# A four-layer graph network kernel: in layer 3, squares summed on ScalarE, and scan, Newton steps and exponentials placed elsewhere in the turn

### What does this kernel compute?

```python
x = concat([nodes[snd], nodes[rcv], edg], -1)
q = x @ Wq + bq
h = _layer_norm(relu(x @ W0 + b0), g0, beta0)
h = _layer_norm(relu(h @ W1 + b1), g1, beta1)
logits = relu(h @ Wf + bf)
m = segment_max(logits, rcv)
e = exp(logits - m[rcv])
w = e / segment_sum(e, rcv)[rcv]
out = leaky_relu(segment_sum(q * w, rcv))
```

### Which lines change?

Squares: each window's square is an activation of its own, 128 x 64, that also gives the sum of its row (`accum_out`), so two reductions on DVE fall away and ACT has eight squares a turn in place of two. The negated peaks of the edges (`minus_peaks_of_edges`) move from DVE to ACT and their PSUM place from bank 3 to bank 7, which `second` also writes. On DVE the reduction and the scan (`peaks`) go to the start of the turn, their short steps between the four masks of `one_hots`; the Newton steps go between the four accumulations of `add_sums`. The variance steps use lags 3 and 5 in place of 3 and 6. On ACT the exponentials (lag 7 in place of 8) stand ahead of `mlp_copy1`. On PE `peaks_of_edges` (lag 7 in place of 8) follows `add_rows` and `mlp_turn1`; `sums` has lag 8 in place of 9, `turn_logits` lag 6 in place of 7. The same MLP functions serve `mlp_nodes`.

```diff
-def mlp_square0(a, k, two, m):
-    s = k.s
+def mlp_square0(a, k, dev, g):
+
+    s, m = k.s, dev.m0 + g.n
     after(a, s.first_done, m + 1)
-    after(a, s.ss_done[0], m)
-    hc = k.bank[5 + two].rearrange("p (g d) -> p g d", g=G)[:, :, D:2 * D]
-    a.activation(k.sq0[:], hc, ACT.Square).then_inc(s.sq_done[0], 1)
-
-
-def mlp_sums0(v, k, m):
-    s = k.s
-    after(v, s.sq_done[0], m + 1)
-    v.tensor_reduce(k.ss[:, 0], k.sq0[:], AX, ALU.add).then_inc(s.ss_done[0], 1)
-
-
-def mlp_sums1(v, k, two, m):
-    s = k.s
-    after(v, s.sq_done[1], m + 1)
-    v.tensor_reduce(k.ss[:, 1], k.sq1[:, two], AX, ALU.add).then_inc(s.ss_done[1], 1)
+    after(a, s.var_done, dev.n0 + g.n - 1)
+    hc = k.bank[5 + g.two].rearrange("p (g d) -> p g d", g=G)[:, :, D:2 * D]
+    for i in range(G):
+        last = a.activation(k.sq0[:, i, :], hc[:, i, :], ACT.Square, accum_out=k.ss[:, g.two, 0, i:i + 1])
+    last.then_inc(s.sq_done[0], 1)
...
-        link = Links(v, s.newton_link, 3)
-        link.run(n)
-        link(v.tensor_tensor(k.yy[:], k.guess[:], k.guess[:], ALU.mult))
-        link(v.scalar_tensor_tensor(k.yy[:], k.yy[:], -0.5, k.var[:], ALU.mult, ALU.mult))
-        link(v.scalar_tensor_tensor(k.rstd[:], k.yy[:], 1.5, k.guess[:], ALU.add, ALU.mult))
-        link.end()
-
-
-def mlp_t(v, k, two, m):
-    s = k.s
+        v.tensor_tensor(k.yy[:], k.guess[:], k.guess[:], ALU.mult).then_inc(s.newton_link, 1)
+        yield
+        after(v, s.newton_link, 3 * n + 1)
+        v.scalar_tensor_tensor(k.zz[:], k.yy[:], -0.5, k.var[:], ALU.mult, ALU.mult).then_inc(s.newton_link, 1)
+        yield
+        after(v, s.newton_link, 3 * n + 2)
+        v.scalar_tensor_tensor(k.rstd[:], k.zz[:], 1.5, k.guess[:], ALU.add, ALU.mult).then_inc(s.newton_link, 1)
+        yield
+
+
+def mlp_t(v, k, dev, g):
+    s, m, two = k.s, dev.m0 + g.n, g.two
     after(v, s.first_done, m + 1)
+    after(v, s.newton_link, 3 * (dev.n0 + g.n + 1))
     after(v, s.hT_p_done[1], m)
...
-def mlp_square1(a, k, two, m):
-
-    s = k.s
+def mlp_square1(a, k, dev, g):
+
+    s, m = k.s, dev.m0 + g.n
     after(a, s.second_done, m + 1)
-    after(a, s.ss_done[1], m - 1)
+    after(a, s.var_done, dev.n0 + g.n + 1)
     after(a, s.logit_done, m - 1)
-    a.activation(k.dots[:, two], second_p(k)[:, :, D], ACT.Copy)
-    a.activation(k.sq1[:, two], second_p(k)[:, :, 0:D], ACT.Square).then_inc(s.sq_done[1], 1)
-
-
-def mlp_logit(v, k, two, out, m):
-
-    s = k.s
+    a.activation(k.dots[:, g.two], second_p(k)[:, :, D], ACT.Copy)
+    for i in range(G):
+        last = a.activation(k.sq1[:, i, :], second_p(k)[:, i, 0:D], ACT.Square, accum_out=k.ss[:, g.two, 1, i:i + 1])
+    last.then_inc(s.sq_done[1], 1)
+
+
+def mlp_logit(v, k, dev, g, out):
+
+    s, m, two = k.s, dev.m0 + g.n, g.two
     after(v, s.sq_done[1], m + 1)
+    after(v, s.newton_link, 3 * (dev.n0 + g.n + 3))
...
-    me_p = bank[3][:, 3 * P:3 * P + G]
-    dev = Deviations(k, first, first + 3)
+    me_p = bank[7][:, 3 * P:3 * P + G]
+    dev = Deviations(k, first, first + 2)
...
+            def minus_peaks_of_edges(g):
+                after(a, s.me_done, g.c + 1)
+                after(a, s.ph_done, g.c - 1)
+                a.activation(k.nme[:, g.two], me_p, ACT.Copy, scale=-1.0).then_inc(s.nme_done, 1)
+
             mlp_pipelined(a, z, [
-                ((2,), lambda g: mlp_copy0(a, k, first + g.n)), ((5,), lambda g: mlp_square1(a, k, g.two, first + g.n)),
-                ((7,), mask_logits),
+                ((2,), lambda g: mlp_copy0(a, k, first + g.n)), ((5,), lambda g: mlp_square1(a, k, dev, g)),
+                ((6,), mask_logits), ((7,), minus_peaks_of_edges), ((7,), exp_logits),
                 ((4,), lambda g: mlp_copy1(a, k, first + g.n)),
-                ((0,), copy_one_hots), ((2,), lambda g: mlp_square0(a, k, g.two, first + g.n)), ((8,), exp_logits),
-                ((8,), exp_peaks)])
+                ((0,), copy_one_hots), ((2,), lambda g: mlp_square0(a, k, dev, g)), ((7,), exp_peaks)])
...
-                after(pe, s.nme_done, g.c, alone=True)
+                after(pe, s.sq_done[1], first + (min(g.n + 3, z.NG) if isinstance(g.n, int) else g.n + 3), alone=True)
...
-                after(pe, s.nme_done, g.c + 1, alone=True)
...
+            def second(g):
+                after(pe, s.nme_done, g.c - 2, alone=True)
+                mlp_second(pe, k, first + g.n)
+
             mlp_pipelined(pe, z, [
-                ((1,), load_blocks), ((9,), sums), ((8,), peaks_of_edges), ((1,), add_rows),
-                ((4,), lambda g: mlp_turn1(pe, k, first + g.n, first + z.NG)),
-                ((0,), turn_one_hots), ((2,), lambda g: mlp_first(pe, k, g.two, first + g.n)), ((7,), turn_logits),
-                ((1,), turn_rows), ((4,), lambda g: mlp_second(pe, k, first + g.n))])
+                ((1,), load_blocks), ((8,), sums), ((1,), add_rows),
+                ((4,), lambda g: mlp_turn1(pe, k, first + g.n, first + z.NG)), ((7,), peaks_of_edges),
+                ((0,), turn_one_hots), ((6,), turn_logits), ((2,), lambda g: mlp_first(pe, k, g.two, first + g.n)),
+                ((1,), turn_rows), ((4,), second)])
...
+            def one_hots_and_peaks(new, old):
+
+                if new:
+                    after(v, s.win_loaded[new.at], loaded(new))
+                    v.tensor_tensor(k.lo[:, new.two], k.win[:, new.at, :, 1], k.b128[:, ds(new.n * G, G)],
+                                    ALU.subtract).then_inc(s.lo_done, 1)
+                if old:
+                    after(v, s.ehT_done, old.c + 1)
+                    v.tensor_reduce(k.ms[:, old.two], mx_p, AX, ALU.max).then_inc(s.ms_done, 1)
+                    steps = peak_steps(old)
+                if new:
+                    after(v, s.lo_done, new.c + 1)
+                    after(v, s.eh_done, new.c - R2 + 1)
+                for i in range(G):
+                    if new:
+                        mask = v.tensor_scalar(k.neg[:, new.at, i, :], k.iotab[:], k.lo[:, new.two, i:i + 1], NEG,
+                                               ALU.not_equal, ALU.mult)
+                    if old and i < 3:
+                        next(steps)
+                if new:
+                    mask.then_inc(s.neg_done, 1)
+
+            def peak_steps(g):
+                after(v, s.cc_done, g.c - 1)
+                after(v, s.ms_done, g.c + 1)
+                before, now = k.peak[:, ds(g.n * G, G)], k.peak[:, ds(g.n * G + 1, G)]
+                fresh = k.fresh[:, ds(g.n * G, G)]
+                v.tensor_tensor_scan(now, fresh, k.ms[:, g.two], k.peak[:, ds(g.n * G, 1)], ALU.add, ALU.max
+                                     ).then_inc(s.now_done, 1)
+                yield
...
+            def sums_and_newton(old, g0, g1):
+                if old:
+                    after(v, s.cc_done, old.c + 1)
+                    after(v, s.s_done, old.c + 1)
+                    nodes = [k.acc[:, ds(b, 1), :].rearrange("p a d -> p (a d)") for b in blocks]
+                steps = dev.newton(v, g0, g1) if g0 or g1 else None
+                for i in range(G):
+                    if old:
+                        after(v, s.sum_link, old.c * G + i)
+                        v.scalar_tensor_tensor(nodes[i + 1], nodes[i], k.cc[:, old.two, i:i + 1], sum_p[:, i, :],
+                                               ALU.mult, ALU.add).then_inc(s.sum_link, 1)
+                    if steps and i < 3:
+                        next(steps)
 
             mlp_pipelined(v, z, [
-                ((0,), one_hots), ((3,), lambda g: mlp_sums0(v, k, first + g.n)),
-                ((6,), lambda g: mlp_sums1(v, k, g.two, first + g.n)), ((3, 6), lambda g0, g1: dev.variances(v, g0, g1)),
-                ((1,), add_gathered), ((8,), minus_peaks_of_edges), ((9,), load_blocks), ((9,), add_sums),
-                ((3, 6), lambda g0, g1: dev.newton(v, g0, g1)), ((3,), lambda g: mlp_t(v, k, g.two, first + g.n)),
-                ((6,), lambda g: mlp_logit(v, k, g.two, k.e[:, g.at], first + g.n)), ((7,), peaks)])
+                ((0, 7), one_hots_and_peaks), ((3, 5), lambda g0, g1: dev.variances(v, g0, g1)), ((8,), load_blocks),
+                ((1,), add_gathered), ((8, 3, 5), sums_and_newton), ((3,), lambda g: mlp_t(v, k, dev, g)),
+                ((5,), lambda g: mlp_logit(v, k, dev, g, k.e[:, g.at]))])
```

More of the change, by code:

```diff
@@ L1071, in turn @@
     def turn(self, g0, g1):
-        return self.n0 + (g0.n if g0 else g1.n + 3)
+        return self.n0 + (g0.n if g0 else g1.n + 2)
     def variances(self, v, g0, g1):
@@ L1076, in variances @@
         if g0:
-            after(v, s.ss_done[0], self.m0 + g0.n + 1)
+            after(v, s.sq_done[0], self.m0 + g0.n + 1)
         if g1:
-            after(v, s.ss_done[1], self.m0 + g1.n + 1)
-        v.tensor_scalar(k.var[:], k.ss[:], 1.0 / D, EPS_MLP, ALU.mult, ALU.add).then_inc(s.var_done, 1)
+            after(v, s.sq_done[1], self.m0 + g1.n + 1)
```

(44 more changed lines are left out.)

### What does the profiler show before the change?

How to read it: one execution, slowest core, us unless ns; L and a number is a source line. 1 busy time by engine, 2 the same in 40 slices (tenths; PEclk the granted TensorE clock), 3 DMA queues, 4 the chain that set the end, 5 groups by cost and what they waited for, 6 DMA issues and landing times. The chain is left out here.

```text
span 16002.1 us, 296513 instructions
## 1 busy us (share of the span) xinstructions
PE 8515.2 (53%) x49436; PEld 7455.5 (47%) x49437; DVE 9891.0 (62%) x37607; ACT 4445.9 (28%) x17066; POOL 9255.8 (58%) x9200
## 2 busy tenths in 40 slices
PE   1000000577777734444477788888888883333334
PEld 1000000477777734444467566666666663333333
DVE  9999996577777743333356666666666665444441
ACT  1022221355555511111100344444444441000001
POOL 0177777666666647777700355555555553777771
PEclk9999999888888855555589888888888885555555
DMA  0000000111111311111133111111111112111112
GB/s 16 11 15 14 15 15 14 26 29 29 29 29 29 28 29 34 34 34 34 33 82 92 49 31 32 32 32 32 31 32 32 32 32 31 27 28 27 28 27 23
DMA packets 1531813, 492.02 MB, mean 31 GB/s; under 512 B 1300270, under 2 KB 1419878, under 8 KB 1531470
## 3 DMA queue, kind: packets, MB, share of 16 engines
q0 software_dynamic: 279040, 306.31, 9.3%
q1 hardware_dynamic: 1252430, 182.60, 7.6%
HBM read 393.00 MB, written 98.20 MB: 31 GB/s over the span
## 5 line engine op out<-in xcount | busy, mean ns | idle before, releaser
L548 POOL DMA_INDIRECT recd_dram<-rec,pos_st x1680 | 1701.2, 1013 | 1209.7 <-ACT pos_st L471 696.5
L595 POOL DMA_INDIRECT rows<-xl_dram,win x1760 | 1676.3, 952 | 989.3 <-DMA win<-recd_dram 513.1
L804 POOL DMA_INDIRECT recs_dram<-rows,place x1760 | 1729.6, 983 | 713.4 <-issue 511.7
L958 POOL DMA_INDIRECT rows<-h_dram,win x1760 | 1667.3, 947 | 729.2 <-issue 535.0
L1192 POOL DMA_INDIRECT rows<-a_dram,win x1760 | 1697.8, 965 | 492.1 <-issue 484.6
L651 PE MATMUL bank<-identb,shared 128*128 128x128 bf16 x1760 | 192.5, 240 | 3010.4 <-DVE shared L729 3007.6
L971 PE MATMUL bank<-rows,ph 128*128 128x64 f32 x3520 | 853.6, 424 | 1531.9 <-DMA rows<-h_dram,win 1531.9
L1087 POOL TENSOR_TENSOR guess<-var,half 128x8 f32<-128x8 f32 x471 | 782.7, 1662 | 1471.4 <-DVE var L1080 1471.3
L651 PEld LDWEIGHTS bank<-identb,shared 128*128 128x128 bf16 x1760 | 119.6, 105 | 3034.5 <-issue 3032.9
L971 PEld LDWEIGHTS bank<-rows,ph 128*128 128x128 f32 x3520 | 783.9, 328 | 1601.6 <-issue 1601.6
L987 DVE TENSOR_SCALAR ph<-iota,lo,win 128x128 f32<-128x128 f32 x1760 | 506.1, 350 | 885.0 <-PE bank L971 884.9
(11 more groups left out here) (257 smaller groups left out, 25397.5 us busy)
## 6 DMA issues: line engine op xcount, KB each, us to landing
win<-recd_dram SPq DMA_DIRECT2D x5280, 10.5 KB, 1.7
shared<-recs_dram SPq DMA_DIRECT2D x520, 134.0 KB, 2.1
rows<-xl_dram,win POOLq DMA_INDIRECT x1760
recs_dram<-rows,place POOLq DMA_INDIRECT x1760
rows<-a_dram,win POOLq DMA_INDIRECT x1760
win<-recs_dram SPq DMA_DIRECT2D x1760, 1.5 KB
rows<-h_dram,win POOLq DMA_INDIRECT x1760
recd_dram<-rec,pos_st POOLq DMA_INDIRECT x1680
```

Of the source, the lines that this page charges most:

```text
L548: pool.indirect_dma_start(k.recd_dram, bass.IndirectOffsetOnAxis(ap=k.pos_st[:, half, c:c + 1].bitcast(U32), axis=0), k.rec[:, half, c, :] ...
L595: pool.indirect_dma_start(k.rows[:, g.at, i, columns], None, k.xl_dram, bass.IndirectOffsetOnAxis(ap=k.win[:, g.at, i, 0:1].bitcast(U32), ...
L804: pool.indirect_dma_start(k.recs_dram, bass.IndirectOffsetOnAxis(ap=k.place[:, g.at, i:i + 1].bitcast(U32), axis=0), k.rows[:, g.at, i, 0: ...
L958: pool.indirect_dma_start(k.rows[:, g.at, i, 0:D], None, table, bass.IndirectOffsetOnAxis(ap=k.win[:, g.at, i, 0:1].bitcast(U32), axis=0)) ...
```

### What were the times without the change?

| | |
|---|---|
| time, median of 3 runs | 16019.66 us (16000.08 to 16032.69) |
| profiled execution | 16004.08 us, its span 16002.1 us |
| busy over the whole span | PE 53%, DVE 62%, ACT 28%, POOL 58% |
| gathers of `mlp_edges` | first 9041.7 us, last 13288.9 us from the start, 1760 (four for each group) |
| granted TensorE clock between 9100 and 13200 us | 0.85 |

### What happened to the run time?

The kernel now needs 3.5% less time.

The changed kernel takes 15453.59 us (median of 3 runs, 15452.12 to 15454.6) against 16019.66 us before: a ratio of 0.9649, 95% interval 0.963 to 0.9668, or 566 us less. The forecast was 15,580 us.

What follows compares the result with a forecast made beforehand. The edge pipeline was taken as a ring of waits around TensorE. Waits of 1.58 us less 0.45 given back, net 1.1 us over 440 turns, save about 490 us, shaded to 440: 15,580 us, range 15,380 to 15,830.

Steps and rivals of the forecast that it cites:

- a ring: Edge pipeline, 9.76 us a turn: waits around TensorE, busy 7.9 us a turn, which waits for exponentials and scan.
- Both TensorE waits should go, 1.58 us: TensorE's waits for exponentials ahead of the sums, 0.80 us a turn, and for the scan ahead of the peaks, 0.78, both vanish.
- The give-back of 0.45 us: Negated peaks, exponentials and second copy in line on ScalarE before TensorE's second matmul: about 2.1 us against 1.7 of other work.
- ScalarE's load: Eight squares for two, at 0.38 us each, raise ScalarE from 4.7 to about 7.2 us a turn, still under TensorE.
- VectorE's two reductions were off TensorE's path: VectorE loses two reductions of 0.41 us, which do not lie on TensorE's path.
- The sum: Edge pipeline: 1.58 us less 0.45, net 1.1 us a turn; 440 turns save about 490 us.
- shaded to 440 us: The saving of about 490 us lowered to 440, since hand-offs tend to cost more than counted.

### Why was the prediction right, and where its steps failed?

**The main cause, as forecast.** The gain comes from taking the scan out of TensorE's way. Before, a turn was a ring: peaks and adding of rows on TensorE, then 5.26 us on VectorE from those rows to the next scan, for which TensorE waited 0.78 us a turn. Moving the peaks behind the adding of rows, with nothing else changed, took the kernel from 16026.83 to 15270.93 us. The change does this, and in addition makes VectorE's chain about 1.1 us shorter; for the time that the change reached, either was enough. The change with TensorE's old order put back takes 15475 us, with VectorE's small steps put back in line (half of what the chain had lost) 15475 us, and with both put back 15703 us, against 15454 us as it stands. With the old order the equal time is partly luck: TensorE waits for the scan again, 0.62 us a turn, and a turn in ten takes over 11 us, while the gap of the next paragraph shrinks and fewer rows are added at the lower clock.

**"Both TensorE waits should go, 1.58 us" failed by half.** The forecast had TensorE's waits for the scan and for the exponentials gone. The scan's wait went. The one ahead of the sums stayed, 0.80 us before and 0.85 us after, for another reason: TensorE's queue reads four block numbers into registers there, 1.00 us a turn. Before the change that load ran while TensorE waited for the exponentials; no wait in the profile before is put down to it, though the load stands in that trace and first in TensorE's list. With the load moved behind the sums the gap there falls to 0.02 us a turn, so the exponentials are in time, and the changed kernel takes 14937.69 us, 516 us less. The Trainium skill, "DMA: Bandwidth & Descriptors" (section Latency and other measured facts), gives a floor of about 600 ns for such a load; the trace has 0.59 us on VectorE's queue (five numbers), but 1.00 us on TensorE's and 0.30 us on SyncE's (four each), and these decide.

**The give-back of 0.45 us had the right cause and nearly the right size.** The forecast gave back 0.45 us for a longer line of work on ScalarE, at whose end TensorE would wait. The line from the peaks through the negated peaks, the four exponentials and the second copy does end in a TensorE wait, of 0.35 us a turn. It stands ahead of the turning of the rows, not of the second matmul as forecast, for `mlp_turn0` waits for the second copy of an older group (lag 4, in this same turn). The load of block numbers then begins only with the second matmul (11004.8 us in the turn shown, the matmul at 11004.71); that this wait is what holds it back was not tried.

**ScalarE's load was priced too high.** The forecast had ScalarE busy 7.2 us a turn, with 0.38 us for each of eight squares; it is 5.60 us, since a square and the reading of its sum start about 0.2 us apart from the next pair. It cost nothing either way: with the squares put back as they were, the time is 15474.73 us. That VectorE's two reductions were off TensorE's path was right by the same run.

**The total came out nearer than its terms, and that is luck.** The sum had 1.58 less 0.45, or 1.13 us of TensorE's idle time gone a turn, shaded to 440 us in all. Idle time fell by 0.62 us a turn only. Another 0.60 us came off TensorE's busy time, which the sum held fixed: it had no term for the clock. In the median turn with rows at full clock that busy time is nearly the same, 6.62 and 6.57 us, so what fell is time at the lower clock: the mean granted clock of the pipeline went from 0.85 to 0.91, which is 30% and 18% of the time at the lower level. Together they make 1.22 us a turn, 535 us of the 550 us by which the spans of the two profiled executions differ (16002.1 and 15452.5 us).

**What stays open.** The order of TensorE alone is 180 us faster than the whole change. The traces show different limits: there VectorE sets the pace (it waits 4.4 us in 300 turns for the rows), and in the changed kernel TensorE does, with its two gaps of 0.35 and 0.85 us. There VectorE's shorter chain buys nothing: with its small steps back in line the time stayed. The order alone with the load moved as well was not tried. Why 33% of the turns of the changed kernel add their rows at half clock, and 6% with the order alone, although TensorE is idle there for about the same share (14% and 16%), was not settled.

### What carries over to other kernels?

Where two engines hand work to and fro, find the ring (which step of one stands between two steps of the other) and change the order so that the slow reply falls behind the next long step: one line of the order was worth more than the whole rework. When a wait is taken away, look at what else ran under it, register loads on the engine's own queue above all: a gap that the profile gives to "issue" may be one. Work on an engine that waits anyway, like VectorE's two reductions in the changed kernel, can be moved without any effect on the time; where VectorE sets the pace, as with the order alone, this was not tried. And two versions with the same time can wait for different things: look at their waits before you conclude that a part has no effect.

### What did the runs show of the hardware?

- A load of four register values is slow on TensorE's queue, 1.00 us, against 0.59 us on VectorE's (five values) and 0.30 us on SyncE's (four) for tables of the same kind, and it holds what is queued behind it: with the load moved behind the sums, the gap ahead of them went from 0.85 to 0.02 us a turn.
- The clock paid as much as the waits, 0.60 of 1.22 us a turn for the change. With the load moved, TensorE's idle share fell from 14% to 9%, the granted clock went from 0.91 to 0.99, and the turns that add rows at half clock from 33% to 2%. The Trainium skill, "TensorE: Matmul & The Clock Gate" (section Part 1: The HAM clock gate), says that the throttled state is the default and that activity releases it; these runs agree in direction (19% idle at 0.85, 14% at 0.91, 9% at 0.99). Share alone doesn't order them: the order of TensorE alone had 16% idle and a clock of 0.94.
- Once in ten turns, as often as the hardware loop goes back, VectorE stands about 3 us with no releaser shown (3.2 us on average, 36 times in 369 turns of the kernel before). Each such stall gave a turn of over 11 us there, 41 of 423. The changed kernel has the stalls too (41, 3.0 us on average), but no turn of that length in 421. As far as these runs show, it takes both the new order and slack on VectorE: with the old order put back 41 of 421 turns took over 11 us although VectorE waits 3.1 us a turn for the rows, and with the new order alone, where VectorE has no slack, 38 of 422. Without the long turns the mean turn before is 9.48 us and not 9.74, so by this estimate they account for about 0.26 us a turn of the gain; it is part of the idle and busy time above and does not come on top.
